# VectorE products of up to five tiles in a ring of two slots

### Which function is being tuned?

```python
e = stack([tbl_m[ids[:, m]] for m in range(32)], axis=1)      # (2048, 32, 16)
x0 = xk = e
for W in (W0, W1, W2):                                        # W0 (32, 32, 64), W1 and W2 (32, 64, 64)
    xk = relu(einsum('bmd,bhd,mhk->bkd', x0, xk, W))          # (2048, 64, 16)
    outs.append(sum(xk, axis=2))
h = concatenate([concatenate(outs, axis=1), dense_ctx], axis=1)   # (2048, 208)
h = maximum(h @ W_top1 + b_top1, 0)
h = maximum(h @ W_top2 + b_top2, 0)
y = h @ W_top3
```

### What does the change do?

A slot holds five tiles in place of three, and there are two slots in place of three. Layer 0 is one VectorE product of five tiles in place of three and two; the x products of layers 1 and 2 are one of five and one of three; layer 2's s products are one of five; layer 1's s products stay one of one tile and one of three. Tiles 0 to 4 of the rows load in one transfer with one semaphore. A step has 8 VectorE products, before it had 12. The place of GpSimd's tiles in layer 1 stays ahead of the one-tile slot, and the transposes stay after the first slot of layer 2.

```diff
-A_GROUPS = ((0, 3), (3, 2))
+A_GROUPS = ((0, 5),)
 NA, NB_ = 3, 2
 POOL_TILES = {1: (0, 4), 2: (5, 3)}
-POOL_SLOT = {1: 3, 2: 0}
-SLOT_TILES = 3
-NSLOT = 3
-SLOTS = {0: (("c", 0, 3), ("c", 3, 2)),
-         1: (("x", 0, 3), ("x", 3, 2), ("x", 5, 3), ("s", 4, 1), ("s", 5, 3)),
-         2: (("x", 0, 3), ("x", 3, 2), ("x", 5, 3), ("s", 0, 3), ("s", 3, 2))}
-X_SLOTS = 3
+POOL_SLOT = {1: 2, 2: 0}
+SLOT_TILES = 5
+NSLOT = 2
+SLOTS = {0: (("c", 0, 5),),
+         1: (("x", 0, 5), ("x", 5, 3), ("s", 4, 1), ("s", 5, 3)),
+         2: (("x", 0, 5), ("x", 5, 3), ("s", 0, 5))}
+X_SLOTS = 2
 TR_SLOT = 1
```

### What does the profiler show before the change?

How to read it: one execution, slowest core, us unless ns; L and a number is a source line. 1 busy time by engine, 2 the same in 40 slices (tenths; PEclk the granted TensorE clock), 3 DMA queues, 4 the chain that set the end, 5 groups by cost and what they waited for, 6 DMA issues and landing times.

```text
span 1352.0 us, 13650 instructions
## 1 busy us (share of the span) xinstructions
PE 1146.5 (85%) x5136; PEld 405.6 (30%) x5136; DVE 1109.0 (82%) x409; ACT 859.4 (64%) x861; POOL 985.5 (73%) x582
## 2 busy tenths in 40 slices
PE   0065899998988889999988998899999888999898
PEld 0021333333333333333333333333333333333243
DVE  0155799999989998999999998899899898999810
ACT  0146666666776777766667777766666776776432
POOL 7758888888888888888888888778888886444100
PEclk9987999999999999999999999999999999999999
DMA  2333333333444443333334444433333443332000
GB/s 47 140 146 104 127 102 124 116 127 143 145 146 147 146 146 130 108 120 124 116 139 148 147 144 146 145 115 103 124 113 138 147 144 146 143 143 99 26 6 0
DMA packets 44185, 162.96 MB, mean 121 GB/s; under 512 B 14580, under 2 KB 26612, under 8 KB 31816
## 3 DMA queue, kind: packets, MB, share of 16 engines
q1 hardware_dynamic: 27736, 157.87, 31.1%
q0 software_dynamic: 16384, 4.23, 3.2%
HBM read 142.64 MB, written 19.41 MB: 120 GB/s over the span
## 4 chain that ended last, share of the span: by engine, by line
PE 43%; DVE 17%; issue 17%; ACT 15%; POOL 4%; DMA 2%; SPq 0%; DVEq 0%; ACTq 0%; POOLq 0%
PE acc L391 37%; DVE slot L331 16%; ACT s_sb L523 9%; POOL emb L270 3%; PE tr L385 2%; ACT x_ps L532 2%; ACT relu L547 1%; POOL pool_prod L291 1%; DMA rep_b<-rows_dram 1%; PE s_ps L468 1%; DVE z L341 1%; ACT s_ps L539 1%; PE x_ps L468 1%; PE tr L468 1%; DMA rep_a<-rows_dram 0%
## 5 line engine op out<-in xcount | busy, mean ns | idle before, releaser
L391 PE MATMUL acc<-slot,w_sb 128*64 128x512 f32 x3840 | 874.3, 603 | 148.0 <-DVE slot L331 147.9
L270 POOL DMA_INDIRECT emb<-in_tbl,ids_sb x512 | 484.5, 946 | 152.4 <-issue 148.5
L391 PEld LDWEIGHTS acc<-slot,w_sb 128*64 128x64 f32 x3840 | 285.1, 138 | 702.5 <-issue 585.6
L331 DVE TENSOR_TENSOR slot<-x_ps,rep_a 128x3072 f32<-128x3072 f32 (+1 forms) x128 | 355.1, 2816 | 65.1 <-ACT x_ps L532 64.8
L291 POOL TENSOR_TENSOR pool_prod<-s_sb,rep_a 128x4096 f32<-128x4096 f32 x32 | 285.9, 8935 | 116.5 <-ACT s_sb L523 116.4
L523 ACT ACTIVATE s_sb<-x_sb 32x1024 f32<-32x1024 f32 x256 | 270.2, 1055 | 3.9
L511 ACT ACTIVATE x_sb<-acc 64x512 f32<-64x512 f32 x256 | 151.5, 592 | 141.7 <-PE acc L391 139.2
L331 DVE TENSOR_TENSOR slot<-x_ps,rep_b 128x3072 f32<-128x3072 f32 x64 | 214.5, 3351 | 31.7 <-PE acc L391 25.6
L331 DVE TENSOR_TENSOR slot<-tr,rep_a 128x3072 f32<-128x3072 f32 x64 | 177.5, 2813 | 71.0 <-DMA rep_a<-rows_dram 64.8
L291 POOL TENSOR_TENSOR pool_prod<-s_sb,rep_b 128x3072 f32<-128x3072 f32 x32 | 216.1, 6754 | 14.4 <-ACT s_sb L523 14.4
L331 DVE TENSOR_TENSOR slot<-s_ps,rep_a 128x3072 f32<-128x3072 f32 (+2 forms) x96 | 216.4, 2281 | 7.2 <-PE acc L391 6.8
(11 more groups left out here) (37 smaller groups left out, 163.3 us busy)
## 6 DMA issues: line engine op xcount, KB each, us to landing
rep_a<-rows_dram SPq DMA_DIRECT2D x32, 1536.0 KB, 8.4
rep_b<-rows_dram SPq DMA_DIRECT2D x32, 1536.0 KB, 8.6
rep_a<-rows_dram SPq DMA_DIRECT2D x32, 1024.0 KB, 10.5
rows_dram<-x0t SPq DMA_DIRECT2D x128, 128.0 KB
emb<-in_tbl,ids_sb POOLq DMA_INDIRECT x512
w_sb<-in_W SPq DMA_DIRECT2D x2, 512.0 KB, 4.8
rows_dram<-x0t SPq DMA_DIRECT2D x32, 32.0 KB
z_dram<-z SPq DMA_DIRECT2D x16, 64.0 KB, 1.6
```

The costliest lines, as they stand in the source:

```text
L270: nc.gpsimd.indirect_dma_start(emb[i % 2][:, m, :], None, tables[m][:, :], bass.IndirectOffsetOnAxis(ap=ids_sb[:, i % IDS, m:m + 1], axis= ...
L331: nc.vector.tensor_tensor(slots[n % NSLOT][:, :, 0:width, :], x[:, :, :].unsqueeze(2).broadcast_to([P, 2, width, CH]), rep_tiles(s, t, wid ...
L391: last = nc.tensor.matmul(bank[H * c:H * c + H, :], weight, moving[:, c, :], start=start, stop=stop)
```

### How long did it take before?

| what | value |
|---|---|
| time, median of 3 (lowest to highest) | 1358.09 us (1350.57 to 1359.32) |
| profiled execution, its own time | 1353.8 us |
| its span | 1352.0 us |
| TensorE (PE) busy | 1146.5 us, 85% |
| VectorE (DVE) busy | 1109.0 us, 82% |
| GpSimd (POOL) busy | 985.5 us, 73% |
| ScalarE (ACT) busy | 859.4 us, 64% |
| granted TensorE clock, mean | 0.984 |

### What was expected?

A loop through all engines, with VectorE and TensorE nearly full, was taken to close each step: 42.4 us against 36.8, some 174 us over about 31 steps. Forecast 1530 us, between 1470 and 1560, with 0.93 for slower by over 1%.

### What happened to the run time?

Run time went up by 19.8%.

The changed kernel takes 1625.45 us (median of 4 runs, 1616.55 to 1633.12) against 1357.17 us before in the same comparison. The ratio is 1.198, with a 95% interval of 1.190 to 1.207: slower by a fifth. The profiled execution has a span of 1631.3 us at a mean granted TensorE clock of 0.895, before 0.984.

What follows compares the result with a forecast made beforehand.

Steps and rivals of the forecast that it cites:

- What fewer instructions bring: VectorE products: four of twelve instructions a step go, at 0.145 us each; at most 0.6 us a step, 19 us in all.
- The loop that closes a step: Chain through all engines from x product to x_ps: 42.4 us a step against 36.8, some 174 us over about 31 steps.
- the durations of TensorE in that sum: TensorE's tiles in the loop, priced at 0.92 us each from 2.77 us for three; five tiles take 4.6 us.
- The transposes two tiles later: TensorE's transposes move behind two more tiles, which adds waiting; the transposes themselves stand in the loop at 1.1 us.
- The single load has slack: The single load of rep_a has slack within a longer step; no time was put on it.
- The way to the other side: TensorE's backlog and ScalarE's order absorb later transposes, x_ps wait stays 0.95 us: about 1340 us; faster by over 1%: 0.03.

### Why the prediction had the direction and not the size

The main cause of the outcome is that VectorE and TensorE work by turns, in a ring of two slots with products of five tiles, and that TensorE idles twice a step for 3.1 us in these turns, after which its granted clock is at the lower of its two levels for some three or six microseconds. With these two gaps filled by matmuls whose results are overwritten, and nothing else changed, the changed kernel took 1508.71 us in place of 1625.45: the clock is 117 of the 268 us. The other 150 us are the longer loop.

- **What fewer instructions bring** was put at 19 us at most. Right: a pair of products took 5.55 us and the five-tile product takes 5.49, about 8 us in all.
- **The loop that closes a step** was read as: x product, its tiles on TensorE, GpSimd's four tiles, the one-tile slot, layer 0's product and tiles, GpSimd's three, layer 2's five, transposes, ScalarE's copies, x product. Right, link by link: the trace after shows this chain from 721.50 to 767.41 us. With the gaps filled a step takes 41.6 us on average, where 42.4 had been summed, and the kernel 150 us more than before, where 174 had been put for the longer loop. This part has the right mechanism and nearly the right size.
- **The step that failed** is the durations of TensorE in that sum: 4.6 us for the five tiles of layer 1 and 4.6 for those of layer 0, taken from a stretch in which the matmuls ran at full clock. So the clock was put at nothing. The same sum puts TensorE into two idle stretches a step, of which it says nothing further. Behind them the granted clock was 0.50, for about six microseconds behind one and about three behind the other, in turn: 32 matmul records took 9.96 or 8.78 us in turn (7.09 with the gaps filled), and 20 took 5.96 or 7.48 (4.51). A step so takes 46.1 us, not 42.4, and the whole 1625 us, not 1530; the clock's 117 us alone carry it past the upper bound of 1560. The Trainium skill ("TensorE: Matmul & The Clock Gate", section "HAM oscillation — how this bites in real kernels") tells of this fall for a kernel whose matmuls wait for transfers; the trace agrees on the effect, here with VectorE as what is waited for.
- **The transposes two tiles later** were named as one of the additions. They count, but not by themselves: in a kernel with two slots and products of at most three tiles they added about 10 us, while taking them forward in the changed kernel brought it from 1625.45 to 1520.45 us. TensorE's busy time fell by 68 us with it, so that a good part of this is probably clock.
- **The single load has slack.** Right for the load of tiles 0 to 4: between 300 and 1300 us layer 0's product waited 20.5 us for TensorE and not at all for that load. Layer 1's three-tile product did wait 26.5 us for the load of tiles 5 to 7, while TensorE was still on the five tiles ahead of it.
- **The way to the other side**, that TensorE's backlog absorbs it all, did not come: from 300 to 960 us TensorE waited for its first product in every layer 0 and layer 1, so there was no backlog.

### What carries over to other kernels?

Here, between two engines that are nearly equally busy, a ring needed room for small pieces more than large instructions. Two slots in place of three cost 74 us, five tiles a product (with the single load) another 66, to save 0.06 us for each instruction less. A third slot of one tile, for the one-tile product alone, took 152 us off the changed kernel (one run, with layer 2's own weights left out). The Trainium skill ("Perfetto Trace Analysis", section "Optimizing Scalar/DVE Operations") says that grouping can improve throughput on an engine that is saturated, and that "breaking up instructions may allow work to be completed sooner" where the engine is not saturated but causes bubbles (idle gaps) on others. VectorE was busy 82% of the span before and 68% after, and the runs agree with the second half: with two slots the kernel took 1443.15 us with small products against 1508.71 with large ones, at mean granted clocks of 0.984 and 0.985.

When a sum of durations makes TensorE wait for some microseconds at a time, the matmuls behind the wait can't be priced from a stretch in which the clock stayed up. Count such gaps a step, and price what follows them at either level of the clock.

### What was not expected of the hardware?

How much a fall of the clock takes: two waits of 3.1 us a step, together a seventh of it, cost 117 us beside the waits themselves, nearly as much as the longer loop (150 us). The same two waits with the transposes ahead of layer 2's tiles cost less: TensorE's busy time was 1207.5 us there, 1275.9 in the changed kernel and 1146.5 before. There the clock fell behind 37 of 56 such waits, and in the changed kernel behind all 51. Nor does the length of a wait decide alone: in the kernel before, the clock stayed at 1.00 behind one of 3.21 us and fell behind one of 2.02 us (0.63 over the next 3 us):

```profile
391.56:394.56 3.00, 3.00 (x14) 1.05 (x16) 3.00 (x2) 1.80 (x2) 3.00 (x1) 1.00 0.34 143
761.61:764.61 3.00, 3.00 (x10) 1.07 (x12) 3.00 (x2) 1.80 (x2) 3.00 (x1) 0.63 0.52 221
```

The columns are stretch, length, busy us and instructions of TensorE, its weight loads, VectorE, ScalarE and GpSimd, the granted clock, DMA share and GB/s. What decides whether the clock falls stays open.

Six matmuls of 512 columns, put into the gaps and writing one half of a bank, took about 5.3 us (736.50 to 741.81 in their trace), and with the two halves in turn 2.75 us, at nearly the same mean clock (0.987 and 0.985). The kernel's own matmuls go in turn; a filler that did not ran over its gap and hid the effect that it was to show.
